# Attention pipeline: half sums on GpSimd, gathers behind the copies, a spread row of zeros, and the first place's own tiles ahead of its wait

## The edit

Four edits. Dropped rows of the gather point at row SLOTS + p of `ye` for partition p (`spare`, made by an iota), where all pointed at row SLOTS. The gathers of a head are issued in slots 2, 6 and 10, behind the copies of `diagonal` in these slots, where they were issued in slots 3, 7 and 11; their scaling moves to slots 5, 9 and 13 and their addition to 7, 11 and 15. The first place of the product with V takes its tiles in the order 14, 15, 13, 12, and its waits for the GpSimd copies and the exchange stand behind the first two. The addition of the two half sums moves from VectorE (first place) to GpSimd (third place, at the end of its slot), and the reciprocal on VectorE from the first place to the last.

```diff
--- before.py
+++ after.py
@@ -106,6 +106,7 @@
         maskb = m.sb("maskb", [P, NT * E], BF16)
         top = m.sb("top", [P, NT, K])
         wsum = m.sb("wsum", [P, NT])
+        spare = m.sb("spare", [P, 1])
         earlier = m.sb("earlier", [P, P], BF16)
         onesb = m.sb("onesb", [P, P], BF16)
 
@@ -254,6 +255,8 @@
             nc.gpsimd.affine_select(out=earlier[:, :], in_=earlier[:, :], compare_op=ALU.is_gt, fill=0.0,
                                     base=0, pattern=[[1, P]], channel_multiplier=-1)
 
+            nc.gpsimd.iota(spare[:, :], pattern=[[0, 1]], base=SLOTS + 1, channel_multiplier=1,
+                           allow_small_or_imprecise_dtypes=True)
             nc.gpsimd.iota(ebase[:, :, :], pattern=[[0, NT], [CAP, E]], base=1, channel_multiplier=0,
                            allow_small_or_imprecise_dtypes=True).then_inc(consts_made, 1)
             for g in range(4):
@@ -416,7 +419,7 @@
 
             rows = ta[:, 0:K, :].rearrange("p k e -> p (k e)")
             flat = top[:, :, :].rearrange("p t k -> p (t k)")
-            link(nc.vector.tensor_scalar(rows, flat, 0.0, float(SLOTS + 1), ALU.is_equal, ALU.mult))
+            link(nc.vector.tensor_scalar(rows, flat, 0.0, spare[:, :], ALU.is_equal, ALU.mult))
             nc.vector.scalar_tensor_tensor(out=keep["index"][:, :, :].rearrange("p t k -> p (t k)"), in0=rows,
                                            scalar=-1.0, in1=flat, op0=ALU.add, op1=ALU.add
                                            ).then_inc(index_done, 1)
@@ -764,10 +767,11 @@
 OUT_LAG = 3 * GT + 2
 LAST = OUT_LAG + TILES
 PV_PLACES = ((12, 16), (0, 4), (4, 8), (8, 12))
-FETCHED = {3: (0, 2), 7: (2, 5), 11: (5, 8)}
-SCALED = {6: (0, 2), 10: (2, 5), 14: (5, 8)}
-ADDED = {8: (0, 2), 12: (2, 5), 15: (5, 8)}
+FETCHED = {2: (0, 2), 6: (2, 5), 10: (5, 8)}
+SCALED = {5: (0, 2), 9: (2, 5), 13: (5, 8)}
+ADDED = {7: (0, 2), 11: (2, 5), 15: (5, 8)}
 RING = 4
+FIRST_TILES = (14, 15, 13, 12)
 ACROSS = (0, 2, 1, 3)
 EARLY = ((0, 2), (4, 6))
 LATE = (2, 4)
@@ -991,7 +995,7 @@
                     nc.gpsimd.indirect_dma_start(
                         out=row(k), out_offset=None, in_=scr["ye"][:, :],
                         in_offset=bass.IndirectOffsetOnAxis(ap=g_index[:, k:k + 1], axis=0),
-                        bounds_check=SLOTS, oob_is_err=True).then_inc(gathered[s["s"] // GT], 16)
+                        bounds_check=SLOTS + P - 1, oob_is_err=True).then_inc(gathered[s["s"] // GT], 16)
 
             def routed(b, s):
 
@@ -1038,16 +1042,23 @@
                 if b == 0 and h == 0 and i < TILES // 2:
                     for t in (2 * i, 2 * i + 1):
                         load_base(0, t)
-                if h == 0 and i == K:
+                if h == 0 and i in ADDED:
                     pool.wait_ge(base_loaded[0], 64 * b + 16)
-                if i - 2 in FETCHED:
-                    wait_gathered(pool, s["head"], i - 2, pool_waits)
+                if i - 3 in FETCHED:
+                    wait_gathered(pool, s["head"], i - 3, pool_waits)
                 if s["diag"]:
                     diagonal(*s["diag"])
                 if i in FETCHED:
                     fetch(b, s)
                 if i in ADDED:
                     routed(b, s)
+                if s["pv"] and s["pv"][2] == 2:
+                    group, g, _ = s["pv"]
+                    tiles = slice(g * GT, (g + 1) * GT)
+                    wait_apart(pool, early_exp, GT * (group + 1), pool_waits)
+                    nc.gpsimd.tensor_tensor(total[:, tiles], half_sum[:, tiles, 0], half_sum[:, tiles, 1], ALU.add
+                                            ).then_inc(sum_step, 1)
+                    wait_apart(pool, sum_step, group + 1, pool_waits)
 
             over_heads(pool, body)
 
@@ -1091,17 +1102,19 @@
                 parity = g % 2
                 tiles = range(*PV_PLACES[place])
                 if place == 0:
+                    tiles = FIRST_TILES
                     pe.wait_ge(copied, GT * (group + 1))
                     wait_pos(pe, oT_done, group)
-                    pe.wait_ge(diag_done, QD * (group + 1))
-                    pe.wait_ge(exchanged[parity], exchanges(s["head"] - (1 if s["s"] < PV_LAG else 0), g))
                 pe.wait_ge(v_loaded[place], 16 * (s["head"] + (1 if s["s"] >= PV_LAG else 0)))
-                for t in tiles:
+                for n, t in enumerate(tiles):
+                    if place == 0 and n == 2:
+                        pe.wait_ge(diag_done, QD * (group + 1))
+                        pe.wait_ge(exchanged[parity], exchanges(s["head"] - (1 if s["s"] < PV_LAG else 0), g))
                     side = t % 2 * DH
                     p_T = moved[:, parity, :, :, t, :] if t < MOVED else turned_sb[:, parity, t - MOVED, :, :, :]
                     last = nc.tensor.matmul(ps[side:side + DH, PV_BANK, :], v[:, t, :], p_T,
-                                            start=(place == 0 and t < tiles[0] + 2),
-                                            stop=(place == GT - 1 and t >= tiles[-1] - 1))
+                                            start=(place == 0 and n < 2),
+                                            stop=(place == GT - 1 and n >= len(tiles) - 2))
                 last.then_inc(pv_done, 1)
 
             def project(s):
@@ -1223,13 +1236,9 @@
                     maximum(s, 1)
                 if s["turn"]:
                     turn_blocks(s)
-                if s["pv"] and s["pv"][2] == 0:
-
+                if s["pv"] and s["pv"][2] == 3:
                     group, g, _ = s["pv"]
                     tiles = slice(g * GT, (g + 1) * GT)
-                    dve.wait_ge(early_exp, GT * (group + 1))
-                    nc.vector.tensor_tensor(total[:, tiles], half_sum[:, tiles, 0], half_sum[:, tiles, 1], ALU.add
-                                            ).then_inc(sum_step, 1)
                     dve.wait_ge(sum_step, group + 1)
                     nc.vector.reciprocal(inv[:, tiles], total[:, tiles]).then_inc(inv_done, 1)
```

## What the kernel has to compute

```python
xn = layernorm(x)
# attention, for each batch b and head h
scores = Q @ K.T / 8
attn = softmax(scores)
out = sum_h (attn @ V) @ W_O[h].T + b_O
# experts: each token picks 8 of 32; those past an expert's 512 rows are dropped
pos = exclusive cumulative count of the token's expert;  keep = pos < CAP
ye = down(silu(min(gate, 7)) * clip(up, -7, 7))          # for each slot of each expert
yp = where(keep, ye[slot], 0) * w
routed = sum of the 8 rows of yp of each token
return x + attention + routed + shared
```

## The kernel as it stood

| what | value |
|---|---|
| time, median of 3 | 3252.4 us (3250.51 to 3258.49) |
| profiled execution: its own time, its span | 3249.26 us, 3247.6 us |
| PE busy, share of the span | 3137.7 us, 97% |
| DVE busy | 2648.4 us, 82% |
| ACT busy | 2014.5 us, 62% |
| POOL busy | 2019.2 us, 62% |
| exponential (ACT L1153) | x1024, mean 1122 ns |
| half-sum addition (DVE L1231), 1500 to 2500 us | x52, mean 524 ns |
| piece of `blocks` to `moved` by DMA (L921) | x1536, median 5.8 us from issue to landing |
| gathers into `ahead_gu`, `ahead_xe` (L991), 1500 to 2500 us | x54, x53, median 3.5 and 6.7 us to landing |

### Its profile

How to read it: one execution, slowest core, us unless ns; L and a number is a source line. 1 busy time by engine, 2 the same in 40 slices (tenths; PEclk the granted TensorE clock), 3 DMA queues, 4 the chain that set the end, 5 groups by cost and what they waited for, 6 DMA issues and landing times.

```text
span 3247.6 us, 54666 instructions
## 1 busy us (share of the span) xinstructions
PE 3137.7 (97%) x13955; PEld 1652.8 (51%) x13956; DVE 2648.4 (82%) x2917; ACT 2014.5 (62%) x3781; POOL 2019.2 (62%) x2051
## 2 busy tenths in 40 slices
PE   7799999898899999999999999999999999999997
PEld 3355444555455555555555554555555555555553
DVE  8712444233999999999999998999999999999994
ACT  4312320333677777777777776777777777777774
POOL 4677770012567666667666666866666676666665
PEclk9899999999999999999999999999999999999999
DMA  8723886665778888888788788988888887887885
GB/s 306 269 71 114 310 274 154 215 226 189 198 189 206 205 203 206 206 205 209 190 205 202 191 198 201 230 206 194 207 203 209 200 208 190 206 199 192 194 206 149
DMA packets 318074, 660.67 MB, mean 203 GB/s; under 512 B 121325, under 2 KB 169208, under 8 KB 317584
## 3 DMA queue, kind: packets, MB, share of 16 engines
q1 hardware_dynamic: 286480, 595.02, 68.9%
q0 software_dynamic: 31488, 64.51, 7.8%
HBM read 198.37 MB, written 159.51 MB: 110 GB/s over the span
## 4 chain that ended last, share of the span: by engine, by line
PE 68%; DVE 2%; issue 2%; DMA 1%; SPq 1%; ACT 1%; ACTq 0%; POOL 0%; DVEq 0%; POOLq 0%
PE at_ps L1072 27%; PE at_ps L1102 26%; PE at_ps L1117 8%; PE at_ps L1085 7%; DMA at_moved<-at_blocks 1%; DVE at_half_max L1199 1%; SPq L921 1%; ACT at_prob L1153 1%; DVE at_blocks L1216 1%; DVE at_total L1231 0%; SPq L781 0%; ACT at_turned_sb L1141 0%; DVE at_neg_max L1204 0%; ACT at_scaled L1165 0%; ACT ahead_xe L1181 0%
## 5 line engine op out<-in xcount | busy, mean ns | idle before, releaser
L1153 ACT ACTIVATE at_prob<-at_ps,at_neg_max 128x1024 f32<-128x1024 f32 x1024 | 1148.8, 1122 | 342.7 <-DVE at_neg_max L1204 314.7
L1199 DVE TENSOR_REDUCE at_half_max<-at_ps 128x1 f32<-128x1024 f32 x1024 | 1203.0, 1216 | 76.3 <-PE at_ps L1072 66.3
L1216 DVE STREAM_TRANSPOSE at_blocks<-at_prob 128x1664 f32<-128x1664 f32 x512 | 974.8, 1904 | 6.6 <-ACT at_prob L1153 2.9
L1011 POOL COPY at_moved<-at_blocks 32x1664 f32<-32x1664 f32 x512 | 802.6, 1568 | 173.5 <-PE at_ps L1102 72.7
L1072 PE MATMUL at_ps<-ahead_k_hl,ahead_q_hh 128*128 128x512 f32 x2048 | 854.2, 417 | 27.2 <-ACT at_prob L1153 20.4
L1102 PE MATMUL at_ps<-at_moved,at_v 128*64 128x512 f32 x3328 | 860.1, 594 | 15.4 <-DMA at_moved<-at_blocks 7.2
L1072 PE MATMUL at_ps<-ahead_k_hl,ahead_q_ll 128*128 128x512 f32 x2048 | 807.1, 394 | 0.0
L1026 POOL TENSOR_TENSOR at_acc<-at_acc,at_scaled 128x256 f32<-128x256 f32 x512 | 375.0, 732 | 374.2 <-ACT at_scaled L1165 325.5
L1072 PEld LDWEIGHTS at_ps<-ahead_k_hl,ahead_q_hh 128*128 128x128 f32 x2048 | 387.5, 189 | 110.0 <-ACT at_prob L1153 37.7
L1165 ACT ACTIVATE at_scaled<-at_ps,at_inv 128x256 f32<-128x256 f32 x512 | 243.0, 475 | 299.3 <-PE at_ps L1117 286.0
L1072 PEld LDWEIGHTS at_ps<-ahead_k_hl,ahead_q_ll 128*128 128x128 f32 x2048 | 389.1, 190 | 64.5
(11 more groups left out here) (113 smaller groups left out, 2641.3 us busy)
## 6 DMA issues: line engine op xcount, KB each, us to landing
at_moved<-at_blocks SPq DMA_DIRECT2D x1536, 208.0 KB, 5.8
ahead_k_hl<-k_parts SPq DMA_DIRECT2D x64, 512.0 KB, 8.1
ahead_q_hh<-q_parts SPq DMA_DIRECT2D x128, 256.0 KB, 4.3
ahead_q_ll<-q_parts SPq DMA_DIRECT2D x128, 256.0 KB, 5.8
xbuf<-pr_zeros SPq DMA_DIRECT2D x32, 512.0 KB, 5.1
q_parts<-pr_part_hi SPq DMA_DIRECT2D x64, 256.0 KB, 2.1
q_parts<-pr_part_lo SPq DMA_DIRECT2D x64, 256.0 KB, 2.4
k_parts<-pr_part_hi SPq DMA_DIRECT2D x64, 256.0 KB, 2.2
```

The lines of the kernel that those rows point to most:

```text
L1011: nc.gpsimd.tensor_copy(moved[r * 32:(r + 1) * 32, parity, r, :, :, :], blocks[r * 32:(r + 1) * 32, parity, r, :, :, :]).then_inc(diag_don ...
L1153: nc.scalar.activation(prob[:, i % 2, half * 1024:(half + 1) * 1024], ps[:, banks[0]:banks[1], :].rearrange("p b c -> p (b c)"), ACT.Exp, ...
L1199: nc.vector.tensor_reduce(half_max[:, i % 2, half:half + 1], ps[:, banks[0]:banks[1], :], AX.XY, ALU.max).then_inc(max_step, 1)
L1216: nc.vector.transpose(blocks[:, parity, :, j, :, :].rearrange("p c t k -> p t c k"), prob[:, (s["s"] - 1) % 2, 0:MOVED * P].rearrange("p ( ...
```

## Measured

Slower: a run takes 2.8% more time than it did.

| | before | changed kernel |
|---|---|---|
| time, median | 3253.5 us (3248.52 to 3258.49, 8 runs) | 3344.01 us (3338.54 to 3346.75, 8 runs) |
| span of the profiled execution | 3247.6 us | 3342.8 us |

The ratio is 1.0277, with a 95% interval from 1.0266 to 1.0288: about 90 us slower, outside the forecast range of 3236 to 3290 us. The fourth is that chain in the kernel before.

A forecast was written before the change was run, and what follows sets the result against it. The prediction took TensorE to set the pace in the attention stage, VectorE close behind. Stalls of +40 us, less 15 for VectorE's relief and 10 for rarer stalls, gave +15: 3267 us, range 3236 to 3290.

The forecast's parts named there:

- The step that was right: GpSimd, slots 10 and 11: work counted in new order puts the half sum near 2667.3, after VectorE is free at 2665.39.
- the wait itself: VectorE in slot 12 starts its next reduction 1.9 us late; TensorE then stalls about 1.1 us once a head.
- the late reduction's start: VectorE's next reduction, at 2665.59 in the old rows, was forecast to start near 2667.5.
- The step that failed: TensorE's stalls, about 1.1 us in slot 12 and 0.2 us in slot 8, were priced at +40 us over 31 heads.
- The savings: Attention stage: 15 us less for VectorE's relief and 10 us less for rarer stalls.
- VectorE's relief: Half-sum addition removed from VectorE, 0.52 us per group of four tiles; counted as 15 us saved.
- rarer stalls: Sporadic stalls in the attention stage, some 10 us in all within reach of the four edits; counted as 10 us saved.
- The forecast's rival: GpSimd issues gathers early enough, or VectorE's slack suffices: no stall, only savings, about 3238 us; faster was given 0.31.

## Review

### Why the prediction was wrong: the wait was found, its price was not

**Main cause.** The forecast was 3267 us, the changed kernel took 3344.01. On GpSimd the half sum stood at the end of slot 11's work, behind two copies and three gathers of slot 10, an addition and three routed additions, and VectorE's reciprocal in slot 12 waited for it: 2.60 us in the head that was read, 138.5 us in 63 pieces over the kernel. That made the maxima and the exponential late, TensorE stood still 1.79 us, and its granted clock then fell from 1.00 to 0.50 for some 3 to 4 us, as it did after 26 of 28 such stalls between 1000 and 3200 us. With only the order of half sum and routed additions exchanged, all else kept, the kernel took 3226.47 us instead of 3344.01: TensorE waited 62 us less for the exponential, and the same matmuls were busy 56 us less.

**The step that was right.** The prediction counted GpSimd's work of slots 10 and 11 in its new order from the durations of the old one, set it against the moment when VectorE is free, and found a wait in slot 12 and a smaller one in slot 8. Both are in the trace, 2.60 and 1.20 us.

**A term too small: the wait itself.** Forecast was 1.9 us at VectorE and a stall of 1.1 us; they were 2.60 and 1.79. The sum of GpSimd's work took the copies of slot 10 to start 4.67 us after those of slot 9, as before; in the changed kernel they start 5.53 us after (1698.13 and 1703.66). GpSimd waited 1.25 us for the scaled tile of slot 10, since ScalarE's three scalings of gathered rows now stand in slot 9, right ahead of it, and since the wait of slot 8 had already shifted the engines. This is read from the trace and was not tried by itself. The forecast also added its own terms short: from the late reduction's start at 2667.5, 2.35 + 0.21 + 1.12 + 0.3 us lead to 2671.5, not to 2671.3, so by them the stall would be 1.3 us.

**The step that failed: what a stall costs.** The prediction priced the stall at its own length and put nothing for what follows it. After it, TensorE ran at half clock: two starts of the scores that lie 4.62 us apart in an undisturbed tile lay 8.31 us apart (1717.03 and 1725.34), which is the 1.79 us of stall and 1.90 us more, nearly all slow matmuls. So most heads lose 1.79 + 1.90 us in slot 12 and 0.24 us in slot 8. Put into the forecast's sum, the stalls at their measured size, 2.03 us in 31 heads, make 63 us instead of 40, and 3290 us instead of 3267; the 56 us of slower matmuls, for which it had no term, make 3346, against 3344.01 measured. When one routed addition was moved out of the way, the stall fell to 0.70 us, the clock stayed at 1.00 in all but two places between 1000 and 3200 us, and the kernel took 3267.85 us: 76 us less, about twice the 34 us by which the recorded wait was shorter, and the matmuls were busy 43 us less. The Trainium skill says, in "TensorE: Matmul & The Clock Gate", section "Part 1: The HAM clock gate", that the array runs at 1.2 or 2.4 GHz, by how busy it has lately been. The trace agrees on the two levels, 0.50 behind the stall and 1.00 in the tiles before it; that stalls of 1.74 and 1.86 us left it at 1.00 shows that the length of the stall alone does not decide.

**The savings.** They were put at 25 us, 15 for VectorE's relief and 10 for rarer stalls, and with the wait gone the four edits save 24 us (ratio 0.9933, 0.9916 to 0.9949). That the totals agree is in part luck, as the split was not borne out: with the half sum back on VectorE the other three edits gave 1.0003 (0.9993 to 1.0012), and the half sum alone on GpSimd gave 0.999 (0.9979 to 1.0000). The saving shows only with all four and the half sum ahead; why is open, and so is which of the gathers, the row of zeros and the first place's order carries a part, as none of them was run alone.

**The other side.** The forecast's rival, that no stall arises and only the savings stand, was given 3238 us. That does not fit its own sum, since 25 us off 3252.4 make 3227. The rival describes the kernel with the half sum ahead of the routed additions, which took 3226.47 us: what it described is what another order of two blocks does, and its 3238 is 12 us too high.

### What to carry to other kernels

A tiny operation moved to an engine with spare time, 62% busy here, inherits that engine's queue: count what stands ahead of it in the same slot, up to its consumer, and place it first. Two parts of a change that are each free (the half sum alone 0.999, the other three edits 1.0003) may collide when the second fills the place that the first relied on. And where TensorE sets the pace, look at the granted clock behind a stall that recurs before pricing it: here 1.8 us of standing still cost 3.7 in most heads.

### What the runs showed of the hardware

In the changed kernel TensorE stalled 28 times for 1.74 us or longer between 1000 and 3200 us while the scores waited for the exponential, mostly some 1.8 us after tens of us of dense matmuls at 1.00. In 26 of these cases a granted clock of 0.50 followed, for 3 to 4 us (longer once, behind a stall of 3.80 us). In the other two, stalls of 1.74 and 1.86 us, the clock stayed at 1.00. With one routed addition less ahead of the half sum, the recurring stall was 0.67 to 0.72 us in most heads and left the clock at 1.00 in each of them. In the kernel before, a recorded idle time of 1.32 us at 2023 us also left it at 1.00. So a longer stall was the one that cost the clock here, but length alone does not decide, and no run varied anything else about the stall.

In the head that was read, each gather of 128 rows held GpSimd for 1.01 to 1.05 us, with 0.88 us of lead before the first of the three.
